# Workspace unit on TensorE: one batch of scores and three output-weight products moved forward in the program

## Time and profile before

| what | value |
|---|---|
| time, median of 3 runs | 529.83 us (529.71 to 530.04) |
| the profiled execution | 529.13 us, span 526.8 us |
| spans of the cores | 523.7 to 526.8 us |
| TensorE busy | 478.4 us (91%) |
| VectorE busy | 392.4 us (74%) |
| ScalarE busy | 331.0 us (63%) |
| GpSimd busy | 251.9 us (48%) |

### The profile page before, as it was taken

The page is one execution under the profiler, slowest core; times in us unless marked ns, Lnnn a source line. Parts: engine busy times, 40 slices in busy tenths (PEclk is TensorE's granted clock), DMA queues, the critical chain, the costliest instruction groups (busy, mean ns, idle before and its releaser), DMA issues. The chain is left out here.

```text
span 526.8 us, 9754 instructions; the slowest of 8 cores (523.7 to 526.8 us)
## 1 busy us (share of the span) xinstructions
PE 478.4 (91%) x3382; PEld 234.1 (44%) x3382; DVE 392.4 (74%) x667; ACT 331.0 (63%) x819; POOL 251.9 (48%) x306
## 2 busy tenths in 40 slices
PE   2898999999999999996899979999989999898994
PEld 0232222222222222336778655555553847456471
DVE  5789899888998788325879777888875557667584
ACT  4528666788776887976786657898851225243312
POOL 2977526189920476777865222846514012021252
PEclk9989999999999999998999999999999999999998
DMA  8599392929775642544002001666500000000022
GB/s 185 70 208 220 52 176 71 162 74 188 201 95 82 85 131 95 141 109 140 11 1 62 2 2 41 176 192 183 149 1 1 2 0 2 1 1 2 0 81 80
DMA packets 40697, 45.79 MB, mean 87 GB/s; under 512 B 7194, under 2 KB 27082, under 8 KB 40650
## 3 DMA queue, kind: packets, MB, share of 16 engines
q1 hardware_dynamic: 39598, 44.02, 38.8%
q10 hardware_dynamic: 1052, 1.16, 0.7%
HBM read 27.57 MB, written 6.42 MB: 65 GB/s over the span
## 5 line engine op out<-in xcount | busy, mean ns | idle before, releaser
L620 DVE TENSOR_REDUCE a_neg_max<-banks 128x2 f32<-128x1024 f32 x128 | 151.0, 1218 | 24.7 <-PE banks L797 23.8
L849 ACT ACTIVATE a_P<-banks 128x512 f32<-128x512 f32 x256 | 135.7, 611 | 47.0 <-PE banks L762 45.8
L762 PE MATMUL banks<-a_Q,a_K 98*128 98x512 bf16 x256 | 80.1, 385 | 1.7 <-ACT a_P L849 0.7
L797 PE MATMUL banks<-a_K,a_Q 96*128 96x512 bf16 x256 | 77.8, 389 | 2.1 <-DVE a_neg_max L620 2.1
L736 PE MATMUL banks<-a_P,a_V 128*32 128x512 f32 x512 | 68.2, 611 | 0.0
L762 PEld LDWEIGHTS banks<-a_Q,a_K 98*128 98x128 bf16 x256 | 20.8, 96 | 83.1 <-ACT a_P L849 50.7
L1808 ACT ACTIVATE c_P<-banks,c_bias 128x128 f32<-128x128 f32 x128 | 45.5, 372 | 3.5 <-DVE c_bias L1644 3.4
L797 PEld LDWEIGHTS banks<-a_K,a_Q 96*128 96x128 bf16 x256 | 22.9, 99 | 28.1 <-issue 4.6
L580 POOL TENSOR_SCALAR x_res<-x_res 128x1024 f32<-128x1024 f32 x8 | 29.0, 3626 | 13.2 <-ACT x_res L879 12.8
L1808 ACT ACTIVATION_READ_ACCUMULATOR c_P<-banks,c_bias 128x1 f32 x128 | 27.2, 212 | 0.0
L1639 DVE TENSOR_REDUCE banks<-banks 128x4 f32<-128x512 f32 x32 | 22.2, 692 | 6.1 <-PE banks L1716 5.3
(11 more groups left out here) (296 smaller groups left out, 1067.0 us busy)
## 6 DMA issues: line engine op xcount, KB each, us to landing
a_Q<-a_q_split SPq DMA_DIRECT2D x42, 128.0 KB, 5.4
a_K<-a_k_split SPq DMA_DIRECT2D x42, 128.0 KB, 7.2
w_first_in<-in_x_dram SPq DMA_DIRECT2D x14, 256.0 KB, 4.8
heads_out<-a_out_sb SPq DMA_DIRECT2D x13, 256.0 KB, 2.1
w_third_in<-in_ctxT_dram SPq DMA_DIRECT2D x8, 256.0 KB, 7.3
x_res<-in_w_upT_dram SPq DMA_DIRECT2D x4, 512.0 KB, 11.4
x_res<-in_w_downT_dram SPq DMA_DIRECT2D x4, 512.0 KB, 8.2
c_KD<-in_ctxT_dram SPq DMA_DIRECT2D x32, 64.0 KB, 3.1
```

Source lines behind the costliest of these rows:

```text
L620: dve.tensor_reduce(neg_max[:, p, 2 * u:2 * u + 2], max_ps[u % 2][:, :, :], AX.X, ALU.max, negate=True).then_inc(max_taken, 1)
L762: pe.matmul(ring(s, use_of(k))[:, :], K[i][:, h, n:n + 128], Q[i][:, h, :], start=True, stop=True).then_inc(scores_filled, 1)
L797: last = pe.matmul(max_ps[u % 2][:, j, :], Q[i][0:KROW, h, m:m + 128], K[i][0:KROW, h, :], start=True, stop=True)
L849: act.activation(P[p][j][:, part, :], ring(s, use_of(k))[:, :], ACT.Exp, scale=SCALE).then_inc(exp_done, 1)
```

```diff
             if both:
-                scores(1, 2)
+                scores(1, 3)
...
                 pe.transpose(ft[:, 0:128], e_top[:, :], identf[:, :]).then_inc(handle_of(wT_filled), 1)
                 warm(2)
             if both:
-                scores(3, 3)
+                value_out(0)
             if f.exists():
 
                 reach(pe, wT_done, n + 1)
...
                 last.then_inc(handle_of(g_filled), 1)
                 warm(2)
             if both:
-                value_out(0)
+                value_out(1)
             if f.exists():
                 reach(pe, g_done, n + 1)
                 turn(U_GT, g, gT_filled)
                 warm(3)
             if both:
-                value_out(1)
+                value_out(2)
             if f.exists():
...
                 last.then_inc(handle_of(wr_filled), 1)
                 warm(6)
             if both:
                 turn_att()
-                value_out(2)
             if f.exists():
                 reach(pe, ws_post_done, n + 1)
```

## The result

The kernel took 539.38 us (median of 6 runs, 538.39 to 541.54) against 529.89 us before in the same comparison: ratio 1.0181, 95% interval 1.016 to 1.0203, so about 9.5 us slower. The profiled execution took 538.86 us. In two comparisons further down, one execution ran with one die at a low clock (581.23 us with the third product put back, 565.82 us with the scores alone); the ratios leave these two out.

What follows compares the result with a forecast made beforehand. It took a chain of short hand-overs, with no engine full, as the bound. Per step 2.74 us later less 0.3 us back leaves 2.4, 7.3 us over three, giving 537.1 us, between 535.2 and 538.5.

Steps and rivals of the forecast that it cites:

- The scores fit into the gap: Before the turn of the choice: TensorE idles 1.24 us, the fourth batch's scores take 1.06 us, so moving them is harmless.
- The products wait, VectorE for TensorE and TensorE for VectorE; 2.4 us in each of three steps: Output-weight products share one bank, each waiting for VectorE's addition of the one before: 2.4 us per step, 7.3 us in all.
- 2.74 was worked out: Workspace product, behind the second and third output-weight products: claimed to start at 429.44 instead of 426.70, 2.74 us later.
- 0.7 was taken: VectorE before the first bank is free: three passes of about 0.7 us each, ending at about 424.65.
- 0.3 us was to come back before the turn of the new workspace: Turn at 430.16: the third product (1.00 us) no longer stands before it, an estimated 0.3 us gained per step.
- the sum of waits was the whole sum: Whole forecast: only waits between TensorE and VectorE were added, 2.4 us in each of three units, 7.3 us in all.
- If the bank waits were already met, 528.3 us: Case for the other side: bank waits met when TensorE reaches them, time 528.3 us; chance of faster 0.03.
- The 0.5 us a step: In the case of met bank waits: relief before the turn at 430.16, 0.5 us in each unit.

## Why the direction and the waiting were forecast right, and the time was not

- **Main cause.** The change made the kernel slower by 9.5 us (529.89 to 539.38) because the third output-weight product of a step was put ahead of the workspace product, while it still had to wait until VectorE had added the bias to the second product and so emptied the one bank they share. TensorE stood for 2.04 us before it; for most of that the workspace product's operand was ready. The gap let TensorE's clock fall as well. With only that product put back the kernel took 530.25 us (ratio 1.0011); with the order kept and a bank for each product, 528.46 us.
- **"The scores fit into the gap": right.** TensorE's wait before the turn of the choice fell from 1.24 to 0.35 us. Moved alone, the scores made each step 0.44 us shorter and the kernel 528.34 us (ratio 0.9969).
- **"The products wait, VectorE for TensorE and TensorE for VectorE; 2.4 us in each of three steps": right in size.** A step at full clock is 32.24 to 32.30 us long instead of 29.91 to 29.93, so 2.3 to 2.4 us more, and 7.0 us in three. From the runs it adds up like this: the scores alone take 0.44 us off a step, the first two products put about 0.6 on, and the third about 2.2. The terms inside were off a little in both directions. The workspace product came 2.43 us later, counted from the turn of the choice, where 2.74 was worked out: the row maxima started before the copy of the turned choice had ended, and the first addition came 0.61 us after the subtraction where 0.7 was taken. Then 0.3 us was to come back before the turn of the new workspace. That turn did come early, 1.91 us late instead of 2.43, but the first mix behind it now waited for the copy of the turned softmax (which ended at 432.06, the mix started at 432.21), so the projections that follow started 2.36 us late: only 0.07 us came back. The two errors nearly cancel, which is luck.
- **The step that failed: that the sum of waits was the whole sum.** The prediction took every matmul at the length it had before, and had no term for the clock, though it had TensorE standing idle for some 2 us where it had been busy. The granted clock was 1.00 in all three steps on all cores before, and 0.95 in two of the three on every core of the profiled execution after. Each fall made a step about 1.35 to 1.65 us longer (33.59 to 33.89 us instead of 32.24 to 32.30). In one of them the third product and the workspace product took 1.64 us longer from start to start. With two extra matmuls put into the wait, whose result nobody reads, the clock stayed at 1.00, all steps were 32.23 to 32.30 us long, and the kernel took 536.91 us, where 537.1 had been forecast without the clock. So some 2.5 us of the 9.5 are the clock (3.0 to 3.5 in the one execution that was profiled), and the range, which ended at 538.5, had left no room for it.
- **"If the bank waits were already met, 528.3 us": near the number, for another reason.** This kernel's waits weren't met, but with a bank for each product they were, and 528.46 us was measured (ratio 0.9994, interval 0.9973 to 1.0015, so no clear gain). The 0.5 us a step was to come from the third product leaving its place before the turn of the new workspace. The steps became 0.4 us shorter, but moving the scores alone already takes 0.44 off, so the products' new place gave nothing.

The fall follows idle time on TensorE and goes when the idle time is filled. The Trainium skill, page "TensorE: Matmul & The Clock Gate", section "What's actually happening", says that the clock gate is throttled by default and that activity releases it. By that rule an engine made to wait can pay again in slower matmuls afterwards, and this trace agrees (0.57 granted after the wait, the third product 1.78 us instead of 1.07).

VectorE worked in program order here: the first product was complete at 422.62 (421.56 + 1.06), and its addition started at 423.20, behind both softmax passes. The Trainium skill, page "TensorE: Matmul & The Clock Gate", section "Architectural detail: the array is 16× 32×32, not 1× 128×128", says that VectorE's queue is a strict first-in, first-out one; these rows agree.

Left open: the gap is the same in all three steps, and in the profiled execution the clock falls in two of them, not the same two on every core. What decides which was not tried.

## What to carry to other kernels

A piece moved into the gap of an in-order engine must be ready when the engine comes to it. Read what it waits for (here the release of a shared bank, which another engine gives late in its own order), and walk that engine's program to the release before counting the piece as filler: the scores, which waited for nothing, gained 0.44 us a step, and the third product, which waited, lost about 2.2. Where a change opens a new gap on TensorE like the 2.04 us here, add a term for the clock to the sum and widen the range on that side; and before giving up a place in the order, see whether a free bank takes the wait away (539.38 to 528.46 us here).

## What the runs showed that had not been expected

- TensorE's clock fell after a wait as short as 2.04 us, with a second wait of 0.45 us shortly ahead of it: granted 0.57 over the next 4 us, back at 1.00 in the 4 us after that.
- The same gap did not always do so: step 1 of core 6 had 2.04 us before the third product too, and the product took 1.07 us at clock 1.00. In this execution each core had the fall in exactly two of three steps, and the cores' spans came out alike (534.7 to 536.6 us). Other executions of the kernel after spread further: cores from 530.3 us at a mean clock of 0.992 to 539.1 us at 0.975. That would fit fewer or more falls on a core, but they have no timeline, so it isn't shown.
- Work that nobody uses made the kernel quicker (539.38 to 536.91 us), as it kept the clock up and lay wholly inside the wait.
